# Stacked Q and K rows: six copies per head in the DRAM scratch, wide transfers back, and the second sequence split on ScalarE and GpSimd

**Profiler page.** How to read it: one execution, slowest core, us unless ns; L and a number is a source line. 1 busy time by engine, 2 the same in 40 slices (tenths; PEclk the granted TensorE clock), 3 DMA queues, 4 the chain that set the end, 5 groups by cost and what they waited for, 6 DMA issues and landing times.

```text
span 1318.2 us, 24709 instructions
## 1 busy us (share of the span) xinstructions
PE 1019.2 (77%) x9950; PEld 548.6 (42%) x9950; DVE 1066.8 (81%) x2782; ACT 505.2 (38%) x953; POOL 107.3 (8%) x82
## 2 busy tenths in 40 slices
PE   5605598988898887479888869487888888877888
PEld 3300022222222114232223314276777777777778
DVE  6409989999999303979899887999998999999984
ACT  3400178787878875110345653122111111111110
POOL 7000000000000002000263350000000000000000
PEclk8655599999999988665599877589989899899889
DMA  2550340000000200172000000000000000000000
GB/s 66 92 86 14 43 56 1 2 1 2 1 2 2 112 17 1 25 98 22 2 0 2 2 1 2 1 2 5 5 4 4 4 4 4 4 4 6 4 4 6
DMA packets 15986, 23.46 MB, mean 18 GB/s; under 512 B 5801, under 2 KB 8317, under 8 KB 15616
## 3 DMA queue, kind: packets, MB, share of 16 engines
q1 hardware_dynamic: 15264, 20.83, 9.1%
q0 software_dynamic: 608, 1.06, 0.3%
HBM read 15.81 MB, written 5.77 MB: 16 GB/s over the span
## 4 chain that ended last, share of the span: by engine, by line
DVE 45%; PE 33%; issue 8%; ACT 7%; DMA 3%; SPq 2%; POOL 1%; ACTq 0%; DVEq 0%; POOLq 0%
PE ps L757 10%; DVE mhalf L1138 7%; PE ps L1012 5%; DVE mhalf L1260 5%; DVE big L1520 4%; PE ps L735 4%; PE ps L1003 4%; ACT probs L556 3%; DMA big<-k_scr 3%; DVE probs L1401 2%; DVE probs L1410 2%; DVE big L1504 2%; DVE probs L1431 2%; DVE big L1303 2%; DVE big L1510 2%
## 5 line engine op out<-in xcount | busy, mean ns | idle before, releaser
L1138 DVE TENSOR_REDUCE mhalf<-ps 128x2 f32<-128x1024 f32 x256 | 300.4, 1219 | 63.4 <-PE ps L724 63.1
L724 PE MATMUL ps<-big 48*128 48x512 bf16 x512 | 159.1, 432 | 71.0 <-DMA big<-k_scr 40.5
L640 ACT ACTIVATE big<-ps 128x512 f32<-128x512 f32 x128 | 69.5, 595 | 324.3 <-PE ps L994 324.3
L556 ACT ACTIVATE probs<-ps 128x512 f32<-128x512 f32 x256 | 137.9, 604 | 118.8 <-PE ps L735 117.4
L735 PE MATMUL ps<-big 51*128 51x512 bf16 x512 | 153.7, 394 | 21.2 <-ACT probs L556 11.7
L1012 PE MATMUL ps<-big 128*128 128x128 f32 x1024 | 149.7, 307 | 2.5
L1012 PEld LDWEIGHTS ps<-big 128*128 128x128 f32 x1024 | 137.1, 216 | 6.2 <-DVE big L1520 4.4
L1003 PE MATMUL ps<-xT,big 128*128 128x128 f32 x1024 | 131.7, 285 | 1.3 <-DVE big L1520 1.3
L1003 PEld LDWEIGHTS ps<-xT,big 128*128 128x128 f32 x1024 | 127.2, 202 | 1.5 <-DVE big L1520 1.5
L994 PE MATMUL ps<-big 64*128 64x32 f16 x4096 | 79.8, 188 | 52.4 <-DVE big L1504 38.5
L1520 DVE SCALAR_TENSOR_TENSOR big<-ps,big 128x1024 f32<-128x1024 f32 x64 | 78.2, 1222 | 41.5 <-PE ps L1003 41.1
(11 more groups left out here) (206 smaller groups left out, 1341.2 us busy)
## 6 DMA issues: line engine op xcount, KB each, us to landing
big<-q_scr SPq DMA_DIRECT2D x36, 128.0 KB, 6.7
big<-k_scr SPq DMA_DIRECT2D x36, 128.0 KB, 7.3
big<-L_ffn_w_down_in SPq DMA_DIRECT2D x1, 2048.0 KB, 7.6
big<-L_ffn_w_up_in SPq DMA_DIRECT2D x1, 2048.0 KB, 12.0
q_scr<-splits SPq DMA_DIRECT2D x2, 768.0 KB, 8.3
k_scr<-splits SPq DMA_DIRECT2D x2, 768.0 KB, 18.4
out_dram<-h SPq DMA_DIRECT2D x16, 64.0 KB, 1.5
big<-sh SPq DMA_DIRECT2D x48, 4.0 KB, 1.8
```

What stands on the lines that cost most here:

```text
L556: act.activation(probs0[v % 4][:, i % 4, :], score_place(i), ACT.Exp, scale=D0 ** -0.5).then_inc(exp_done, 1)
L724: pe.matmul(ps[:, pair_banks(p)[par], :], QS[rows, u, x, qt * P:(qt + 1) * P], KS[rows, u, x, kh * QC:(kh + 1) * QC], start=True, stop=Tru ...
L1138: dve.tensor_reduce(mhalf[:].rearrange("p (r c) k -> p r c k", r=2)[:, :, c, kh], ps[:, at:at + 2, :], X, ALU.max).then_inc(max_read, 1)
```

**Old kernel.**

| what | value |
|---|---|
| median of 3 runs | 1317.94 us (1314.14 to 1318.3) |
| the profiled execution, its time and its span | 1319.97 us, 1318.2 us |
| VectorE busy | 1066.8 us, 81% of the span |
| TensorE busy (products) | 1019.2 us, 77% |
| ScalarE, GpSimd busy | 505.2 us, 107.3 us |
| VectorE maxima of layer 0 (L1138), 256 | 300.4 us, 1219 ns each |
| TensorE products for them (L724), 512 | 159.1 us, 432 ns each; idle before them 71.0 us, 40.5 of it ended by the K stacking transfers |
| granted TensorE clock, mean of the span | 0.842 |

**Task.**

```python
q = jax.nn.relu(inputs @ wq + bq)          # layer 0; layer 1 has no relu
k = jax.nn.relu(inputs @ wk + bk)
v = jax.nn.relu(inputs @ wv + bv)
...
scores = jnp.einsum('bqhd,bkhd->bhqk', q, k) / np.sqrt(HEAD_DIM).astype(np.float32)
attn = jax.nn.softmax(scores, axis=-1)
out = jnp.einsum('bhqk,bkhd->bqhd', attn, v).reshape(b, s, h)
```

**Patch.** The scratch now holds, per head, its six rows of parts together in stacked order, so each stored part is written once per row that uses it (12 stores per sequence instead of 2). The stores go out part by part, as each is ready. Coming back, one transfer covers 48 partitions (96 in layer 1) where each row of 8 (16) had its own: four per sequence in layer 0, two in layer 1. Sequence 0 in layer 0 has the heads of its first unit in four transfers of their own, for which alone the first pairs wait. The parts of sequence 1 in layer 0 are made on ScalarE (casts) and GpSimd (subtractions) instead of VectorE, and its value products stand between the pairs 8 to 15 of the maxima, in other PSUM banks.

```diff
-Q_PART = (0, 0, 1, 0, 2, 1)
-K_PART = (0, 1, 0, 2, 0, 1)
+Q_PART = (0, 0, 0, 1, 1, 2)
+K_PART = (0, 1, 2, 0, 1, 0)
+NR = len(Q_PART)
...
-        q_scr = nc.dram_tensor("q_scr", [3, C, NTOK], BF16).ap()
+        q_scr = nc.dram_tensor("q_scr", [H0, NR, D0, NTOK], BF16).ap()
...
+        PROJ_BANK = ((2, 3, 4, 5), (2, 7, 0, 1))
+        V_BANK = ((6, 7), (2, 7))
...
-            def send_splits(b, scr, rows_, done, sent):
-
-                for w in range(2):
-                    sp.wait_ge(done, 6 * b + 3 * w + 3)
-                    sp.dma_start(scr[w][:, :, b * S:(b + 1) * S].rearrange("s c t -> c s t"),
-                                 splits[0:rows_, w]).then_inc(sent, 16)
-                sp.wait_ge(sent, 32 * (b + 1))
+            def send_rows(b, w, scr, rows_, done, n, sent):
+
+                parts = (Q_PART, K_PART)[w]
+                for i in range(3):
+                    sp.wait_ge(done, n + i + 1)
+                    for r in range(NR):
+                        if parts[r] == i:
+                            sp.dma_start(scr[:, r, :, b * S:(b + 1) * S], splits[0:rows_, w, i, :]).then_inc(sent, 16)
...
-            def stack(b):
-
-                for r in range(len(Q_PART)):
+            def stack(b, groups, landed):
+
+                for scr, dst in ((q_scr, Q8), (k_scr, K8)):
                     for par in range(2):
-                        at = 64 * par + D0 * r
-                        qsrc = q_scr[Q_PART[r], :, b * S:(b + 1) * S].rearrange("(g r d) t -> r d g t", r=2, d=D0)
-                        ksrc = k_scr[K_PART[r], :, b * S:(b + 1) * S].rearrange("(g r d) t -> r d g t", r=2, d=D0)
-                        sp.dma_start(Q8[at:at + D0, b, :, :], qsrc[par]).then_inc(stack_in[b], 16)
-                        sp.dma_start(K8[at:at + D0, b, :, :], ksrc[par]).then_inc(stack_in[b], 16)
+                        rows_ = scr[:, :, :, b * S:(b + 1) * S].rearrange("(g a) r d t -> a (r d) g t", a=2)[par]
+                        sp.dma_start(dst[64 * par:64 * par + SHIFT0, b, groups, :], rows_[:, groups, :]).then_inc(landed, 16)
...
-            send_splits(0, (q_scr, k_scr), C, split_done, split_out)
+            for w in range(2):
+                send_rows(0, w, (q_scr, k_scr)[w], C, split_done, 3 * w, split_out)
+            sp.wait_ge(split_out, 16 * 2 * NR)
             sp.wait_ge(zeroed, 1)
-            stack(0)
-            send_splits(1, (q_scr, k_scr), C, split_done, split_out)
+            stack(0, slice(0, 2), first_in)
+            stack(0, slice(2, 8), stack_in[0])
+            for w in range(2):
+                send_rows(1, w, (q_scr, k_scr)[w], C, cut_done[w], 0, split_out)
             send_shift(0)
-            stack(1)
+            sp.wait_ge(split_out, 16 * 4 * NR)
+            stack(1, slice(0, 8), stack_in[1])
...
+            for i in range(2):                                       # GpSimd
+                for w, src in enumerate((q_cm, k_cm)):
+                    left = tmp[:].rearrange("p t c -> p (t c)")[:, S * w:S * w + S]
+                    pool.wait_ge(cut_done[w], i + 1)
+                    if i == 0:
+                        pool.tensor_tensor(left, src[:, S:2 * S], splits[:, w, 0, :], ALU.subtract).then_inc(cut_left[w], 1)
+                    else:
+                        pool.tensor_tensor(splits[:, w, 2, :], left, splits[:, w, 1, :], ALU.subtract).then_inc(cut_done[w], 1)
...
+                if b:                                                # ScalarE
+                    for w, src in enumerate((q_cm, k_cm)):
+                        act.wait_ge(proj_out, 4 * b + 2 * w + 2)
+                        act.wait_ge(split_out, 16 * 2 * NR)
+                        act.activation(splits[:, w, 0, :], src[:, S:2 * S], ACT.Copy).then_inc(cut_done[w], 1)
...
+            for w in range(2):
+                act.wait_ge(cut_left[w], 1)
+                act.activation(splits[:, w, 1, :], tmp[:].rearrange("p t c -> p (t c)")[:, S * w:S * w + S], ACT.Copy)\
+                    .then_inc(cut_done[w], 1)
...
-            act.wait_ge(split_out, 64)
+            act.wait_ge(split_out, 16 * 4 * NR)
...
-            pe.wait_ge(v_out, NT)
-            pe.wait_ge(stack_in[0], 16 * 24)
+            pe.wait_ge(first_in, 16 * 4)
             for p in range(STEPS0 + LEAD0):
+                if p == STEPS0:
+                    pe.wait_ge(stack_in[0], 16 * 4)
                 max_task(p, 1)
                 max_task(p, 0)
+                if 8 <= p < 8 + KT:
+                    values(KT + p - 8)
                 if p == STEPS0 - 1:
+                    pe.wait_ge(v_out, NT)
                     turn_max(0)
```

More of the change, by code:

```diff
@@ L201, in build_tower @@
         g_ps, in_ps, acc_ps, t_ps = ps[:, 2:4, :], ps[:, 4:6, :], ps[:, 6, 0:C], ps[:, 7, :]
-        q_scr = nc.dram_tensor("q_scr", [3, C, NTOK], BF16).ap()
-        k_scr = nc.dram_tensor("k_scr", [3, C, NTOK], BF16).ap()
-        q1_scr = nc.dram_tensor("q1_scr", [3, E1, NTOK], BF16).ap()
-        k1_scr = nc.dram_tensor("k1_scr", [3, E1, NTOK], BF16).ap()
+        q_scr = nc.dram_tensor("q_scr", [H0, NR, D0, NTOK], BF16).ap()
+        k_scr = nc.dram_tensor("k_scr", [H0, NR, D0, NTOK], BF16).ap()
+        q1_scr = nc.dram_tensor("q1_scr", [H1, NR, D1, NTOK], BF16).ap()
+        k1_scr = nc.dram_tensor("k1_scr", [H1, NR, D1, NTOK], BF16).ap()
         out_v = out.rearrange("b (t p) c -> p (b t) c", p=P)
@@ L225, in build_tower @@
         split_done, split_out = sem("split_done"), sem("split_out")
+        first_in = sem("first_in")
+        cut_done = [sem(f"cut_done_{w}") for w in range(2)]
+        cut_left = [sem(f"cut_left_{w}") for w in range(2)]
         stack_in = [sem(f"stack_in_{b}") for b in range(B)]
@@ L402, in _ @@
             for b in range(B):
[L403 to L409, removed]
+                for w in range(2):
+                    send_rows(b, w, (q1_scr, k1_scr)[w], E1, split1_done, 6 * b + 3 * w, split1_out)
+                sp.wait_ge(split1_out, 16 * 2 * NR * (b + 1))
+                for scr, dst in ((q1_scr, QS1), (k1_scr, KS1)):
+                    sp.dma_start(dst[0:SHIFT1, b, :, :],
+                                 scr[:, :, :, b * S:(b + 1) * S].rearrange("h r d t -> (r d) h t")).then_inc(stack1_in[b], 16)
             for b in range(B):
@@ L522, in _ @@
                         act.wait_ge(proj, 4 * b + 2 * i + j + 1)
-                        act.activation(dst[:, b * S + j * QC:b * S + (j + 1) * QC], ps[:, 2 + 2 * i + j, :], ACT.Relu,
+                        act.activation(dst[:, b * S + j * QC:b * S + (j + 1) * QC], ps[:, PROJ_BANK[b][2 * i + j], :], ACT.Relu,
                                        bias=cols[:, i:i + 1]).then_inc(proj_out, 1)
+                if b:
[3 more added lines that the diff above has]
+                        act.activation(splits[:, w, 0, :], src[:, S:2 * S], ACT.Copy).then_inc(cut_done[w], 1)
                 for kt in range(KT):
@@ L528, in _ @@
                     act.activation(vall[:, 4 * b:4 * b + 4, kt, :, 0:D0],
-                                   ps[:, 6 + kt % 2, 0:C].rearrange("p (g h d) -> p g h d", g=4, h=HL),
+                                   ps[:, V_BANK[b][kt % 2], 0:C].rearrange("p (g h d) -> p g h d", g=4, h=HL),
                                    ACT.Relu).then_inc(v_out, 1)
+            for w in range(2):
+                act.wait_ge(cut_left[w], 1)
+                act.activation(splits[:, w, 1, :], tmp[:].rearrange("p t c -> p (t c)")[:, S * w:S * w + S], ACT.Copy)\
+                    .then_inc(cut_done[w], 1)
             act.wait_ge(sem("gt_in"), 32)
@@ L693, in _, with values @@
             last.then_inc(fold_made, 1)
+            def values(t):
+                b, kt = divmod(t, KT)
+                if kt >= 2:
+                    pe.wait_ge(v_out, t - 1)
+                elif b:
+                    pe.wait_ge(proj_out, 6)
+                o = ps[:, V_BANK[b][kt % 2], 0:C]
+                pe.matmul(o, xT[:, t * P:(t + 1) * P], wts[:, 2, :], start=True, stop=False)
+                pe.matmul(o, ones[0:1, :], rows[0:1, 0, :], start=False, stop=True).then_inc(v_done, 1)
             for b in range(B):
@@ L701, in _ @@
                     for j in range(2):
-                        if b:
-                            pe.wait_ge(proj_out, 4 * (b - 1) + 2 * i + j + 1)
                         at = b * S + j * QC
-                        pe.matmul(ps[:, 2 + 2 * i + j, :], wts[:, i, :], xT[:, at:at + QC], start=True, stop=True)\
+                        if b and i == 0:
+                            pe.wait_ge(proj_out, 4)
+                            pe.wait_ge(v_out, KT)
+                        pe.matmul(ps[:, PROJ_BANK[b][2 * i + j], :], wts[:, i, :], xT[:, at:at + QC], start=True, stop=True)\
                             .then_inc(proj, 1)
[L707 to L712, removed]
+                if b == 0:
+                    for t in range(KT):
+                        values(t)
             def rows_of(par, k):
@@ L778, in _ @@
```

(16 more changed lines are left out.)

**Outcome.** The kernel now needs 3.3% less time.

The kernel after takes 1274.43 us (median of 4 runs, 1271.06 to 1276.11) against 1318.12 us for the kernel before (median of 4): ratio 0.9668, 95% interval 0.9641 to 0.9695, 43.7 us less. The profiled execution took 1273.70 us, its span is 1271.9 us.

What follows compares the result with a forecast made beforehand. The prediction took the stacking transfers' pace, not compute, to set the start of everything after them, with VectorE's pairs setting the pace from there. Sum: 1318 - 41 + 5 = 1282 us, 8 in 10 between 1269 and 1298.

Steps and rivals of the forecast that it cites:

- the first pair starts about 57 us: Start of layer 0's maxima: first pair at about 57 us instead of 98.5, 41 us earlier, once its 768 KB land.
- value products cost 5 us: TensorE, between pairs of maxima: sequence 1's eight value products cost at most 10.6 us, nearly nothing at fast clock; 5 taken.
- I count nothing in layer 1: Layer 1's first maxima: they had waited for the value evictions, not the transfers, so no gain was counted there.
- the other 2.3 MB hide behind the pairs: Layer 0, after the first unit's 768 KB: the remaining 2.3 MB have 36 us of pairs to hide behind.
- The strongest way to slower: Doubled store bytes at stacking pace, 57 us: first pair about 101 us, value products 10.6, total about 1331; slower by over 0.3%: 0.04.

**Why the prediction was right.**

The forecast was 1282 us, 1269 to 1298, as 1318 less 41 for an earlier first pair and plus 5 for value products; measured were 1274.43 us, 43.7 less than before (ratio 0.9668, interval 0.9641 to 0.9695).

**The main cause.** The first pair of maxima starts 47.6 us earlier, at 50.9 us instead of 98.5, since TensorE no longer waits for 3,072 KB that came in 24 pieces of 8 partitions. It needs only 768 KB at first, which come in four transfers of 48. With the narrow pieces and the wait for all of them put back, and everything else of the change kept, the first pair started at 97.7 us and the kernel took 1317.75 us, 1.0002 of the time before (0.9971 to 1.0033). So the early stores and the split on other engines, without the two, bring 0.8 us at the first pair. That the totals are so nearly equal is partly luck: in that kernel the value products between the pairs cost 6.5 us, and its attention loop happened to run 5.8 us shorter than before, at a higher granted clock (0.98 for 0.96).

**The two parts overlap.** First pair and time by what was kept:

| | wait for all 3,072 KB | first unit (768 KB) apart |
|---|---|---|
| pieces of 8 partitions | 97.7 us; 1317.75 us | 53.1 us; 1280.32 us |
| transfers of 48 partitions | 69.6 us; 1293.38 us | 50.9 us; 1274.43 us |

The two times in the right column are not clear of each other (ratios to before 0.9672 to 0.9770 and 0.9641 to 0.9695); their first pairs, each read from one profile, differ by 2.2 us.

The unit apart alone brings the first pair forward by 44.6 us, the width alone by 28.1, both by 46.8: 26 us less than their sum, because beyond some point the transfers are not what is waited for. In the chain of the kernel after, TensorE's projection of the second sequence ends at 50.92 us and the first pair starts at 50.92. More transfer speed would bring nothing more there.

**The step "the first pair starts about 57 us".** Right that the long wait goes, but 6 us too late, and another wait ends last than I had. The stores moved 243 KB per us, not the 200 taken from one earlier store, and ended at 43.4 us rather than 46 to 48. I then let the first unit's transfers set the start. Its last were issued by 45.2 us and landed a median 4.7 us later, before TensorE's projection of the second sequence was done at 50.92: that projection is a floor that I had not named.

**The step "value products cost 5 us".** Measured, 6.3 us. From the first pair to the first product with V the kernel after takes 71.8 us, the kernel before 65.5, and with the eight value products moved ahead of the pairs it is 65.5 us again. Interleaving them is still the cheaper place by 3.6 us (first product with V at 122.7 us instead of 126.3). At the granted clock of 0.5, the 1.2 GHz level, that this stretch has, a pair of products and a value pair take about 2.0 us together, where VectorE needs 1.13 for its reduction: eight times 0.85 is 6.8 us. The 5 was taken between two ends, 10.6 at the slow clock and nearly nothing at the fast one, and neither held. The fast clock did not come (0.50 from 59 to 76 us), and the 10.6 added up durations of products that overlap: two of a pair go by in 0.54 us, not 0.86, and two of a value pair in 0.72, not 0.80. That the 5 came near is partly luck.

**The step "I count nothing in layer 1".** It held for the wait: its first maxima follow a value eviction in both kernels. The way there from the end of layer 0's attention got 4.2 us longer all the same, by the clock (below).

**The step "the other 2.3 MB hide behind the pairs"** held: between 50.92 and 165 us no transfer stands in the chain of the kernel after.

**The strongest way to slower**, doubled store bytes at the old stacking pace, did not happen: stores of 128 partitions ran at more than four times the 54 KB per us of the 8-partition loads, so twice the stored bytes moved the start of the stacking only from 41.3 to 43.4 us.

**What the sum leaves.** From the stages, -47.6 + 6.3 gives -41.3 us; the profiled spans differ by 46.3. The rest is mostly TensorE's clock: the attention loop took 8.9 us less after the change (granted clock 1.00 instead of 0.88 in its last part), and 4.2 of them were lost on the way to layer 1, where the same 164 products took 40.9 us instead of 36.5 (granted clock 0.67 instead of 0.71). The sum had no term for the clock. Of six kernels with the changed loop three, the kernel after among them, ran it in 342.6 to 342.8 us and the others in 345.7, 350.3 and 352.8, so these last 5 us are not settled as a gain of the change.

**What to carry to other kernels.**

When a stage waits for data that went through DRAM, first ask how much of it the first piece of work needs: giving the first unit transfers and a wait of its own brought the first pair forward by 44.6 us here, even with pieces of 8 partitions. Then see how many partitions one transfer covers: transfers of 48 (768 KB) instead of 8 (128 KB) doubled the pace, from 62 to 134 GB/s, though width and size were not tried apart, and storing each row as often as it is read back is a fair price for that. Once the wait is gone, work that was hidden in it (here 6 us of splits on VectorE, and 6 to 10 us of value products on TensorE) is on the path, and has to be moved off it or between other work.

**What the runs showed of the hardware.**

- With 24 pieces of 128 KB and 8 partitions to issue, SyncE issued the first 15 in 0.3 us each in the kernel before and needed 1.6 to 3.6 us for each one after. Such a list also holds up what stands behind it: the last Q part of the second sequence was ready at 53.5 us, and its store was issued at 66.66. The count alone does not set this: of pieces of 32 and 96 KB, 36 went out without a slower one (12.3 us).
- The same 24 pieces at a quarter of the size, 32 KB, landed 768 KB in 9.8 us (78 KB per us), faster per byte than 128 KB pieces did in a long queue (57 KB per us, 3,072 KB from 43.4 to 97.6 us, with stores of the second sequence beside them from 67 us on). Why was not tried.
- A loop with the same instructions ran its last part at a granted clock of 0.88 or 1.00, 86 or 76 us, in kernels that differ only ahead of it. That is 0.8% of the whole time, larger than what the split (6 us) or the value products between the pairs (6.3 us) cost here, and can only be told apart by stage, not by the total.
